# A sequence of four cross-attention layers: the order of SyncE's DMAs in a step turned round, and TensorE's waits written out

## The chip, the cores and the metric

The kernel runs on one core of a Trainium2 chip. The metric is the device time of one execution in microseconds. Before the change it is 2145.42, the median of three runs (2144.45 to 2145.77). The engines are TensorE (PE in the profile; PEld is its weight load), VectorE (DVE), ScalarE (ACT), GpSimd (POOL) and SyncE (SP), which issues nearly all DMAs here.

## The reference

For 64 batches, x (128 tokens x 160 channels) goes through four attention layers of 20 heads of 8 channels over 77 context tokens of 256 channels, each with an output projection, a bias and the residual. The names of the layers differ, their core is this:

```
q = heads(x @ Wq); k = heads(ctx @ Wk); v = heads(ctx @ Wv)
p = softmax(q k^T / sqrt(8))
x = merge(p v) @ Wout + bout + x
```

In the batches as they are drawn, the image tokens of layers 0 to 2 are empty. Layer 3 takes the last four of the 77 context tokens as image tokens, with keys and values of their own, and adds to their scores 0.5 times the cosine between `p @ text` (per head and token) and each image token:

```
qsem = l2norm(einsum('bhst,bte->bhse', probs_t, text))
fused = scores_ip + 0.5 * einsum('bhse,bne->bhsn', qsem, l2norm(ip))
x = merge(p v + (softmax(fused) * mask) v_ip) @ Wout + bout + x
```

## The kernel before

All work is a pipeline of units c, one unit for one layer of one batch: `layer(c) = c % 4`, `batch(c) = c // 4 - c % 4`. So four batches are in the pipeline at a time, each in another layer. The five engines run the same function `step(k, t)` for t from -10 to 271, each with its own list of pieces, in the order in which they are written. Steps 20 to 235 are a hardware loop of 9 turns with 24 steps each (six batches); the rest is written out before and after it. Engines meet only by semaphores: a piece waits until a counter has reached a threshold, which in the loop depends on k and so stands in a register that the engine computes.

What TensorE does in step t, in this order: scores(t) (line 743), which are 14 products of 32 rows each, packed four at a time into the array, one in each of four row groups (banks z of PSUM tile `ps_s`); the turned result of an older unit and the queries of the next (715, 722, 874); product(t-2) (818), exp(scores) times values; the output projection (885, 890); `turn_top(t)` (804), the transpose of the row maxima, the tops; `second(t-1)`; then turn_back (851) and, by step, the values, keys and gram matrices of coming batches. `second(t-1)` is `exponents` (774) for layers 0 to 2: the scores are computed again, transposed, with the tops as one more row of the queries, so that they come out reduced by their maximum. For layer 3 it is `turn` (790): 14 transposes of scores that VectorE has reduced and ScalarE has exponentiated.

The tops have to go from one tile to 20 rows of another, across partitions, and that is a DMA: ScalarE copies them out of PSUM (`top_t`, line 1013, semaphore `top_evac`), SP moves them with four small DMAs (`move_top`, line 585, `q_sb<-top_t`), and `exponents` waits for them (`top_ready`) one step later. `top_t` is a single tile: ScalarE writes the next tops into it only when the move of the last is over.

SP has these pieces, one list for all steps. By t % 4: at 0 `place_values` (568: four DMAs that put the values of a batch into rows, `v_rows`, wait for ScalarE's `vb_evac` of the step before), `next_x` (521, three DMAs), and the tops; at 1 the tops; at 2 `next_context` (515), `place_gram` (578: four DMAs, wait for VectorE's `g_evac`), `share_values` (554) and the tops; at 3, where no tops are, `store` (527, three DMAs). Every 24 steps `next_six` (542) and `save_values` (547, `v_dram<-v_six`). SP is in order: a piece that waits, or one that takes long to issue, holds all behind it. product waits for `v_rows` (`v_ready`), gram_wave (838) waits for the gram blocks eight and more steps later.

Of the kernel before, what the change touches and what calls it, by code (L numbers as in the profile page):

```python
# [8 lines left out]
B, S, C = 64, 128, 160  # L9
# [124 lines left out]
def topped(c):  # L134
    return exists(c) and layer(c) != L - 1
# [52 lines left out]
def e_values(t):  # L188
    return 0 <= values_batch(t) < B
# [6 lines left out]
def e_gram(t):  # L196
    return 0 <= gram_batch(t) < B
# [6 lines left out]
def e_six_load(t):  # L204
    return e_six(t + 10)
# [6 lines left out]
def e_share(t):  # L212
    return 0 <= last_batch(t) < B
# [13 lines left out]
def build(nc, a):  # L227

    ctx = ExitStack()
    with ctx:  # L230
# [277 lines left out]
        def _(sp):  # L508
            sp.wait_ge(setup, N_SET)

            def next_context(k, b, t):

                sp.wait_ge(k_psum, raised(k, e_keys, t - 5))
                at = b % NC * 2 * CX
                sp.dma_start(context[:, at:at + 2 * CX], of_batch(k, a["ctx"], b)).then_inc(ld_c[b % NC], 16)

            def next_x(k, b, t):

                sp.wait_ge(x_ready, raised(k, out, t - 4 + LAG))
                for to, source in parts(x_in[b % NX], of_batch(k, a["x"], b)):  # L520
                    sp.dma_start(to, source).then_inc(ld_x[b % NX], 16)
# [7 lines left out]
            def next_six(k, t):  # L529


                six = six_at(t + 10)
                n = min(NC, B - NC * six)
                sp.wait_ge(six_psum, raised(k, e_six, t))
                if k is None:
                    source = a["ctx"][NC * six:NC * six + n, :, :]
                else:
                    source = a["ctx"][bass.ds(k * NC + NC * six, n), :, :]
                source = source.rearrange("b p (a n) -> p a b n", a=2)
                to = ip_six[:, :].rearrange("p (a b n) -> p a b n", a=2, n=NIP)  # L540
                for kt in range(2):
                    sp.dma_start(to[:, kt, 0:n, :], source[:, kt, :, TXT:T]).then_inc(ld_six, 16)
# [44 lines left out]
                      .then_inc(top_ready[c % 3], 16)  # L587

            def step(k, t):
                if e_values(t - 1):  # L590
                    place_values(k, t - 1)
                if e_six_load(t):
                    next_six(k, t)
                if t % 4 == 2 and 0 <= (t + 10) // 4 < B:
                    next_context(k, (t + 10) // 4, t)
                if e_gram(t - 3):
                    place_gram(k, t - 3)
                if e_share(t - 1):
                    share_values(k, t - 1)
                if topped(t):  # L600
                    move_top(k, t)
                if t % 4 == 0 and 0 <= (t + 8) // 4 < B:
                    next_x(k, (t + 8) // 4, t)
                if e_six(t - 1):
                    save_values(k, t - 1)
                if ip(out_step(t - 1)):
                    store(k, t - 1)

            run(sp, step)
            store(None, T_END)  # L610
# [4 lines left out]
        def _(pe):  # L615
# [141 lines left out]
            def exponents(k, c):  # L757


                t = c + 1  # L760
                pe.wait_ge(top_ready[c % 3], raised(k, TOPPED_IN[c % 3], c, per=64, first=0))
                for j in range(2):
                    for kind in range(2):
                        for z in range(4):
                            if j >= groups_in(z):
                                if out(t):
                                    project_rest(k, t, kind)
                                continue
                            if j == kind == 0 and not topped(c + 1):
                                bank_read(k, c + 1, z)  # L770
                            n, _, at = chunk(kind, 2 * z + j)
                            lo, col = QUAD * z, j * GT + kind * FIRST
                            to = z * 512 + (2 * j + kind) * S
                            ins = pe.matmul(ps_s[0:n, to:to + S], k_blocks[c % 3][lo:lo + QUAD, col:col + n],  # L774
                                            q_sb[c % 3][lo:lo + QUAD, j * S:(j + 1) * S], start=True, stop=True)
                            if kind == 1 and j == groups_in(z) - 1:
                                ins.then_inc(e_psum, 1)

            def turn(k, c):

                pe.wait_ge(p_clear, raised(k, ip, c))
                if not exists(c + 1):
                    pe.wait_ge(s_sub, raised(k, ip, c, per=4))
                for i, z in enumerate(BANKS):
                    pe.wait_ge(x_exp, raised(k, ip, c - 1, per=4, more=i + 1))
                    for j in range(groups_in(z)):
                        for kind in range(2):
                            n, at, _ = chunk(kind, 2 * z + j)
                            to = z * 512 + (2 * j + kind) * S
                            ins = pe.transpose(ps_s[0:n, to:to + S], probs[:, at:at + n], ident[:, :])  # L790
                    ins.then_inc(e_psum, 1)
# [712 lines left out]
```

## Time and profile before

| | us |
|---|---|
| median of 3 runs | 2145.42 |
| the profiled execution | 2145.77 |
| its span | 2143.7 |
| TensorE busy | 2028.4 (95% of the span) |
| VectorE busy | 1480.5 (69%) |
| ScalarE busy | 1111.0 (52%) |
| GpSimd busy | 458.7 (21%) |
| DMA queue of SP | 16.0% of 16 engines' span |

The profile is that of one execution. Busy time is the time in which an engine has an instruction in work. Some instructions aren't counted as busy time and stand in no view: those that only wait for a semaphore or compute a register. "Idle before" is the time in which an engine had nothing in work ahead of an instruction, with what ended it. An issue of SP is the time for which the DMA instruction holds SP, not the transfer.

### The profile page before, as it was taken

The numbers are of one execution on the slowest core, as the hardware profiler recorded it, in microseconds if no ns is written. First come the engines' busy times: TensorE is split into PE (matmuls) and PEld (weight loads), VectorE is DVE, ScalarE is ACT, GpSimd is POOL, SyncE is SP. The second block draws the span as 40 slices with busy tenths as digits, with TensorE's granted clock in tenths as the row PEclk, the third lists the DMA queues.
The fourth block names the chain that finished last, engine by engine and source line by source line (L and its number), as shares of the span: only waits on it lengthen the run. The fifth ranks groups of instructions, "written<-read, shape, count | busy, mean of one in ns | idle before, by whom it ended". The sixth has DMA issues, their size and how long they took to land.

```text
span 2143.7 us, 76616 instructions
## 1 busy us (share of the span) xinstructions
PE 2028.4 (95%) x26906; PEld 1738.0 (81%) x26906; DVE 1480.5 (69%) x4449; ACT 1111.0 (52%) x2925; POOL 458.7 (21%) x870
## 2 busy tenths in 40 slices
PE   1799999999999999999999999999999999999976
PEld 1578888888888888888888888888888888888864
DVE  3247777777677677767767776777677777777764
ACT  0245555555555555555555554555555555555531
POOL 1112122222212222221221222222122222222210
PEclk9799999999999999999999999999999999999986
DMA  3111211111121211112111111211211121121000
GB/s 92 49 49 47 55 46 52 47 53 47 43 55 46 55 44 53 47 43 55 46 51 47 46 53 46 53 47 45 53 47 48 51 53 47 43 57 38 25 13 5
DMA packets 108584, 101.44 MB, mean 47 GB/s; under 512 B 42240, under 2 KB 84952, under 8 KB 108184
## 3 DMA queue, kind: packets, MB, share of 16 engines
q1 hardware_dynamic: 104556, 92.88, 16.0%
q8 instruction: 239, 3.92, 0.8%
q10 hardware_dynamic: 3628, 3.33, 0.6%
q14 instruction: 161, 1.32, 0.2%
HBM read 34.13 MB, written 5.41 MB: 18 GB/s over the span
## 4 chain that ended last, share of the span: by engine, by line
PE 92%; DVE 3%; issue 3%; SPq 1%; ACTq 1%; DMA 1%; ACT 1%; DVEq 0%; POOLq 0%; POOL 0%
PE ps_s L743 13%; PE ps_c L818 12%; PE ps_s L774 10%; PE ps_c L885 7%; PE ps_k L645 6%; PE ps_k L838 6%; PE ps_q L722 5%; PE ps_c L874 5%; PE ps_s L790 5%; PE ps_k L670 5%; PE ps_k L843 4%; PE ps_c L851 4%; PE ps_c L890 3%; PE ps_k L673 2%; PE ps_q L804 1%
## 5 line engine op out<-in xcount | busy, mean ns | idle before, releaser
L1133 DVE TENSOR_REDUCE top<-ps_s 128x6 f32<-128x462 f32 (+3 forms) x1024 | 511.1, 544 | 72.5 <-PE ps_s L743 63.2
L1028 ACT ACTIVATE p_t<-ps_s 116x512 f32<-116x512 f32 (+1 forms) x768 | 375.3, 544 | 65.8 <-PE ps_s L774 59.1
L743 PE MATMUL ps_s<-k_blocks,q_sb 32*128 32x231 f32 (+1 forms) x3584 | 322.6, 382 | 17.7 <-issue 15.8
L818 PE MATMUL ps_c<-p_t,v_rows 116*27 116x128 f32 (+1 forms) x7168 | 283.5, 280 | 6.0 <-ACT p_t L1028 5.2
L1358 POOL TENSOR_TENSOR k_blocks<-k_sb,mask_k 128x231 f32<-128x231 f32 x384 | 212.0, 573 | 261.0 <-PE ps_s L774 242.7
L743 PEld LDWEIGHTS ps_s<-k_blocks,q_sb 32*128 32x128 f32 x3584 | 218.1, 185 | 61.1 <-issue 23.5
L1173 DVE TENSOR_TENSOR weighted<-ps_k,probs 128x462 f32<-128x462 f32 (+1 forms) x256 | 142.3, 556 | 177.3 <-PE ps_k L843 175.3
L818 PEld LDWEIGHTS ps_c<-p_t,v_rows 116*27 116x27 f32 (+1 forms) x7168 | 211.3, 107 | 42.4 <-issue 19.8
L774 PE MATMUL ps_s<-q_sb,k_blocks 32*116 32x128 f32 (+1 forms) x5376 | 223.4, 285 | 16.8 <-DMA q_sb<-top_t 8.5
L1056 ACT ACTIVATE o_t<-ps_c 128x256 f32<-128x256 f32 x256 | 98.2, 384 | 254.5 <-PE ps_c L874 189.4
L774 PEld LDWEIGHTS ps_s<-q_sb,k_blocks 32*116 32x116 f32 (+1 forms) x5376 | 184.6, 177 | 48.2 <-issue 21.8
L1367 POOL TENSOR_TENSOR weighted<-weighted 128x720 f32<-128x720 f32 x64 | 92.9, 1451 | 599.0 <-DVE weighted L1173 599.0
L838 PE MATMUL ps_k<-gram,p_t 116*128 116x154 f32 x896 | 197.5, 302 | 3.1 <-DVE weighted L1173 3.1
L645 PE MATMUL ps_k<-context,wk 128*128 128x154 f32 (+1 forms) x1024 | 156.6, 295 | 40.1 <-DVE minus L1124 39.6
L885 PE MATMUL ps_c<-o_t,wo_lead 128*128 128x128 f32 x1024 | 184.1, 303 | 2.4 <-ACT o_t L1056 2.4
L885 PEld LDWEIGHTS ps_c<-o_t,wo_lead 128*128 128x128 f32 x1024 | 135.2, 192 | 54.9 <-issue 50.9
L645 PEld LDWEIGHTS ps_k<-context,wk 128*128 128x128 f32 x1024 | 140.5, 192 | 40.6 <-issue 40.5
L1186 DVE RECIPROCAL recip<-ps_c 128x21 f32<-128x21 f32 x256 | 75.7, 296 | 131.5 <-PE ps_c L851 127.5
L843 PE MATMUL ps_k<-gram,p_t 115*128 115x115 f32 (+1 forms) x896 | 165.3, 265 | 0.0
L890 PE MATMUL ps_c<-o_t,wo_tail 32*128 32x128 f32 x1024 | 163.5, 279 | 0.0
L1041 ACT ACTIVATE u_sb<-ps_c 128x256 f32<-128x256 f32 x256 | 98.1, 383 | 122.4 <-PE ps_c L818 122.4
L1013 ACT ACTIVATE top_t<-ps_q 20x128 f32<-20x128 f32 x192 | 51.0, 266 | 209.3 <-PE ps_q L804 202.1
(117 smaller groups left out, 3728.4 us busy)
## 6 DMA issues: line engine op xcount, KB each, us to landing
v_rows<-v_img SPq DMA_DIRECT2D x128, 227.4 KB
context<-in_ctx SPq DMA_DIRECT2D x64, 336.0 KB, 3.0
q_sb<-top_t SPq DMA_DIRECT2D x576, 6.0 KB
v_rows<-v_img SPq DMA_DIRECT2D x64, 115.2 KB
v_rows<-v_img SPq DMA_DIRECT2D x64, 112.2 KB
v_rep<-v_dram SPq DMA_DIRECT2D x64, 50.0 KB
q_sb<-top_t SPq DMA_DIRECT2D x192, 2.0 KB
gram<-g_img SPq DMA_DIRECT2D x64, 46.3 KB
```

The lines of the kernel that those rows point to most:

```text
L645: ins = pe.matmul(o[:, :, 0:n], w_rows(wk, l, kt, m, 128), cx_pair(p, kt, 0, n), start=kt == 0, stop=kt == 1)
L743: ins = pe.matmul(ps_s[:, z * 512 + j * GT:z * 512 + j * GT + n], q_sb[c % 3][lo:lo + QUAD, j * S:(j + 1) * S], k_blocks[c % 3][lo:lo + QU ...
L774: ins = pe.matmul(ps_s[0:n, to:to + S], k_blocks[c % 3][lo:lo + QUAD, col:col + n], q_sb[c % 3][lo:lo + QUAD, j * S:(j + 1) * S], start=Tr ...
L818: ins = pe.matmul(ps_c[t % 2][32 * (g % 4):32 * (g % 4) + UC, g // 4 * S:(g // 4 + 1) * S], v_rows[b % NC][0:n, v:v + UC], p_t[c % 3][0:n, ...
L838: pe.matmul(ps_k[:, to:to + 2 * T], p_t[c % 3][0:n, at:at + S], gram[b % NX][0:n, 0:2 * T], start=j == 0, stop=False, skip_group_check=True)
L843: ins = pe.matmul(ps_k[:, to:to + m], p_t[c % 3][0:n, at:at + S], gram[b % NX][0:n, 2 * T:2 * T + m], start=False, stop=True, skip_group_c ...
L885: pe.matmul(ps_c[(t - LAG) % 2][:, j * S:(j + 1) * S], o_rows(wo_lead, l, j), o_t[:, 0:S], start=j == 0, stop=False, skip_group_check=True)
L890: ins = pe.matmul(ps_c[(t - LAG) % 2][:, j * S:(j + 1) * S], o_rows(wo_tail, l, j)[TAIL:LEAD, :], o_t[TAIL:LEAD, S:2 * S], start=False, st ...
L1028: act.activation(to, source, ACT.Exp, scale=SCALE).then_inc(p_ready, 1)
L1133: dve.tensor_reduce(top[c % 2][:, z * BH:z * BH + m], s.rearrange("p (h t) -> p h t", t=T)[:, :, 0:n], AX.X, ALU.max).then_inc(s_top, 1)
L1173: dve.tensor_tensor(weighted[:, lo * T:hi * T], ps_k[:, 0:(hi - lo) * T], probs[:, lo * T:hi * T], ALU.mult).then_inc(w_ready, 1)
L1358: pool.tensor_tensor(k_blocks[c % 3][:, j * GT:(j + 1) * GT].rearrange("p (h t) -> p h t", t=T), keys_of(l, b // 2)[:, at:at + T].unsqueez ...
```

## The change

It has two parts. SP's list is written in another order: what loads ahead first, then the stores, then the tops, then the values, then the gram blocks. With that the gram blocks are placed one step after they are made and no longer three. On TensorE, `exponents` waits for `ot_evac` ahead of its block where there is an output step, and `bank_read` (before each of the four banks) is called in every unit, in `turn` too, where it was left out if `turn_top` had waited for the same tops just before.

```diff
--- before.py
+++ after.py
@@ -587,24 +587,24 @@
                       .then_inc(top_ready[c % 3], 16)
 
             def step(k, t):
+                if t % 4 == 2 and 0 <= (t + 10) // 4 < B:
+                    next_context(k, (t + 10) // 4, t)
+                if t % 4 == 0 and 0 <= (t + 8) // 4 < B:
+                    next_x(k, (t + 8) // 4, t)
+                if e_six_load(t):
+                    next_six(k, t)
+                if e_six(t - 1):
+                    save_values(k, t - 1)
+                if e_share(t - 1):
+                    share_values(k, t - 1)
+                if ip(out_step(t - 1)):
+                    store(k, t - 1)
+                if topped(t):
+                    move_top(k, t)
                 if e_values(t - 1):
                     place_values(k, t - 1)
-                if e_six_load(t):
-                    next_six(k, t)
-                if t % 4 == 2 and 0 <= (t + 10) // 4 < B:
-                    next_context(k, (t + 10) // 4, t)
-                if e_gram(t - 3):
-                    place_gram(k, t - 3)
-                if e_share(t - 1):
-                    share_values(k, t - 1)
-                if topped(t):
-                    move_top(k, t)
-                if t % 4 == 0 and 0 <= (t + 8) // 4 < B:
-                    next_x(k, (t + 8) // 4, t)
-                if e_six(t - 1):
-                    save_values(k, t - 1)
-                if ip(out_step(t - 1)):
-                    store(k, t - 1)
+                if e_gram(t - 1):
+                    place_gram(k, t - 1)
 
             run(sp, step)
             store(None, T_END)
@@ -758,6 +758,8 @@
 
 
                 t = c + 1
+                if out(t):
+                    pe.wait_ge(ot_evac, raised(k, out, t))
                 pe.wait_ge(top_ready[c % 3], raised(k, TOPPED_IN[c % 3], c, per=64, first=0))
                 for j in range(2):
                     for kind in range(2):
@@ -766,7 +768,7 @@
                                 if out(t):
                                     project_rest(k, t, kind)
                                 continue
-                            if j == kind == 0 and not topped(c + 1):
+                            if j == kind == 0:
                                 bank_read(k, c + 1, z)
                             n, _, at = chunk(kind, 2 * z + j)
                             lo, col = QUAD * z, j * GT + kind * FIRST
@@ -782,6 +784,7 @@
                 if not exists(c + 1):
                     pe.wait_ge(s_sub, raised(k, ip, c, per=4))
                 for i, z in enumerate(BANKS):
+                    bank_read(k, c + 1, z)
                     pe.wait_ge(x_exp, raised(k, ip, c - 1, per=4, more=i + 1))
                     for j in range(groups_in(z)):
                         for kind in range(2):
```

SP in steps 16 and 17, before. Each row is an instruction; what it waits for stands in brackets.

```order
L568 DMA v_rows<-v_img 77x756 [waits vb_evac]
L568 DMA v_rows<-v_img 39x756
L568 DMA v_rows<-v_img 38x756
L568 DMA v_rows<-v_img 77x756
L585 DMA q_sb<-top_t 6x2x128 [waits top_evac]
L585 DMA q_sb<-top_t 6x2x128 x2
L585 DMA q_sb<-top_t 2x2x128
L521 DMA x_in<-in_x 80x128 [waits x_ready]
L521 DMA x_in<-in_x 48x128
L521 DMA x_in<-in_x 32x128
L585 DMA q_sb<-top_t 6x2x128 [waits top_evac]
L585 DMA q_sb<-top_t 6x2x128 x2
```

And now, from the same step's tops on:

```order
L585 DMA q_sb<-top_t 6x2x128 [waits top_evac]
L585 DMA q_sb<-top_t 6x2x128 x2
L585 DMA q_sb<-top_t 2x2x128
L568 DMA v_rows<-v_img 77x756 [waits vb_evac]
L568 DMA v_rows<-v_img 39x756
L568 DMA v_rows<-v_img 38x756
L568 DMA v_rows<-v_img 77x756
L578 DMA gram<-g_img 77x154 [waits g_evac]
L578 DMA gram<-w_img 39x154
L578 DMA gram<-g_img 38x115
L578 DMA gram<-g_img 77x115
L585 DMA q_sb<-top_t 6x2x128 [waits top_evac]
```

The four v_rows stood ahead of the tops (L585, two rows and one) of their step; they and the four gram issues, which come from two steps later, stand now between the tops of step 16 and those of step 17. x_in has gone ahead of them all.

TensorE in the loop, a step with t % 4 == 1, from the transpose of the tops on, before (`top_ready2` is one of three semaphores for the tops' move):

```order
L804 MATMUL ps_q<-ident,top 20x128 [waits top_evac,q_evac]
L761 ISA
L774 MATMUL ps_s<-q_sb,k_blocks 116x128 [waits top_ready2]
L774 MATMUL ps_s<-q_sb,k_blocks 116x128 x3
L774 MATMUL ps_s<-q_sb,k_blocks 115x128 x4
L774 MATMUL ps_s<-q_sb,k_blocks 116x128 x3
```

And now:

```order
L807 MATMUL ps_q<-ident,top 20x128 [waits top_evac,q_evac]
L763 ISA [waits ot_evac]
L755 REGISTER_ALU [waits top_ready2]
L776 MATMUL ps_s<-q_sb,k_blocks 116x128 [waits s_top]
L755 REGISTER_ALU
L776 MATMUL ps_s<-q_sb,k_blocks 116x128 [waits s_top] x2
L755 REGISTER_ALU
L776 MATMUL ps_s<-q_sb,k_blocks 116x128 [waits s_top]
L776 MATMUL ps_s<-q_sb,k_blocks 115x128 x4
L776 MATMUL ps_s<-q_sb,k_blocks 116x128 x3
```

Register instructions stand now between the first, the second and the last bank of the block.

TensorE in the scores of the step after, before:

```order
L738 REGISTER_ALU [waits k_ready]
L743 MATMUL ps_s<-k_blocks,q_sb 128x231 [waits p_ready]
L738 REGISTER_ALU
L743 MATMUL ps_s<-k_blocks,q_sb 128x231 [waits p_ready] x2
L738 REGISTER_ALU
L743 MATMUL ps_s<-k_blocks,q_sb 128x154 [waits p_ready]
L743 MATMUL ps_s<-k_blocks,q_sb 128x231 x3
```

And now:

```order
L743 MATMUL ps_s<-k_blocks,q_sb 128x231 [waits p_ready,k_ready]
L743 MATMUL ps_s<-k_blocks,q_sb 128x231 [waits p_ready] x2
L743 MATMUL ps_s<-k_blocks,q_sb 128x154 [waits p_ready]
L743 MATMUL ps_s<-k_blocks,q_sb 128x231 x3
```

The thresholds are the same numbers as those in the block above, so that they are computed once, there, and no register instruction stands among the banks here.

## Rows read from the trace of the kernel before

**Rows 1.** The page, part 4, the chain: shares of the span by engine.

```profile
PE 92%; DVE 3%; issue 3%; SPq 1%; ACTq 1%; DMA 1%; ACT 1%; DVEq 0%; POOLq 0%; POOL 0%
```

**Rows 2.** The waits: engine line <- waited for: us in total, times, longest.

```profile
PE ps_s L774 <- DMA q_sb<-top_t: 8.5, 3, 5.9
...
SPq L568 <- ACT v_img L993: 446.6, 64, 31.3
```

**Rows 3.** The timeline of SP, one batch: start us, us, what [idle before].

```profile
997.02 3.25 SPq L568 DMA_DIRECT2D v_rows<-v_img  x4
1000.94 3.09 SPq L585 DMA_DIRECT2D q_sb<-top_t  x4
...
1007.81 3.07 SPq L585 DMA_DIRECT2D q_sb<-top_t  x4
...
1011.59 0.88 SPq L578 DMA_DIRECT2D gram<-g_img  x1
...
1013.36 1.49 SPq L578 DMA_DIRECT2D gram<-g_img  x2
...
1027.32 1.71 SPq L568 DMA_DIRECT2D v_rows<-v_img  x2
```

**Rows 4.** The timeline of TensorE, the same batch.

```profile
1012.61 1.07 PE L818 MATMUL ps_c<-p_t,v_rows 116*27 116x128 f32 x28
...
1015.33 0.81 PE L774 MATMUL ps_s<-q_sb,k_blocks 32*116 32x128 f32 x19
```

**Rows 5.** The timeline of the start, steps 4 and 12.

```profile
77.42 0.27 ACT L1013 ACTIVATE top_t<-ps_q 20x128 f32<-20x128 f32 x1 [1.07 <-PE ps_q L804]
...
78.21 3.72 SPq L585 DMA_DIRECT2D q_sb<-top_t  x4
...
83.22 0.94 PEld L774 LDWEIGHTS ps_s<-q_sb,k_blocks 32*116 32x116 f32 x28 [1.52 <-DMA q_sb<-top_t]
...
86.20 1.92 PE L818 MATMUL ps_c<-p_t,v_rows 116*27 116x128 f32 x28 [1.74 <-ACT p_t L1028]
...
134.04 3.09 SPq L585 DMA_DIRECT2D q_sb<-top_t  x4
...
138.50 0.81 PE L774 MATMUL ps_s<-q_sb,k_blocks 32*116 32x128 f32 x19
```

**Rows 6.** The timeline of a batch in which v_six is saved.

```profile
313.52 3.08 SPq L585 DMA_DIRECT2D q_sb<-top_t  x4
...
323.07 0.35 SPq L547 DMA_DIRECT2D v_dram<-v_six  x1
...
327.39 0.81 PE L774 MATMUL ps_s<-q_sb,k_blocks 32*116 32x128 f32 x19
```

**Rows 7.** Line 521: issues, min/median/max in ns, first and last start.

```profile
L521 SPq DMA_DIRECT2D x_in<-in_x x192: 315/350/1682, 13.5 to 1942.9; - x192
```

**Rows 8.** Windows: busy us of each engine, TensorE clock, DMA share, GB/s.

```profile
1003.00:1004.00 1.00, 1.00 (x18) 0.84 (x20) 0.90 (x5) 0.48 (x1) 0.76 (x3) 1.00 0.30 96
```

**Rows 9.** The timeline of the start, ScalarE and TensorE, steps 8 to 14.

```profile
104.27 0.27 ACT L1013 ACTIVATE top_t<-ps_q 20x128 f32<-20x128 f32 x1 [1.20 <-PE ps_q L804]
...
116.45 2.00 PE L774 MATMUL ps_s<-q_sb,k_blocks 32*116 32x128 f32 x28
...
144.22 1.14 PE L774 MATMUL ps_s<-q_sb,k_blocks 32*116 32x128 f32 x28
```

**Rows 10.** Windows, the columns of rows 8: after the tops of step 4.

```profile
86.00:90.00 4.00, 3.80 (x56) 3.24 (x56) 0.00 (x0) 0.82 (x3) 0.00 (x0) 0.50 0.33 92
```

**Rows 11.** The timeline: ScalarE's exponents, and weight loads of L743 in narrow windows.

```profile
1008.11 1.96 ACT L1028 ACTIVATE p_t<-ps_s 116x256 f32<-116x256 f32 x4 [0.33 <-PE ps_s L774]
...
1010.12 0.18 PEld L743 LDWEIGHTS ps_s<-k_blocks,q_sb 32*128 32x128 f32 x1
...
1010.12 0.27 PEld L743 LDWEIGHTS ps_s<-k_blocks,q_sb 32*128 32x128 f32 x2
...
1026.62 0.20 PEld L743 LDWEIGHTS ps_s<-k_blocks,q_sb 32*128 32x128 f32 x4
```

## Prediction

> **What bounds the kernel now.** I read the page's chain first: the reader is to see that 92% of the path to the end is TensorE work, and that next to nothing of it is DMA or SP [rows 1]. So a step's length is the length of TensorE's row of instructions in it, and anything that makes TensorE late is paid in full. Next the two lists of waits. TensorE waits for the move of the head tops (`q_sb<-top_t`) 3 times in the whole run, 8.5 us together; the DMA queue of SyncE, on the other hand, waits 446.6 us for ScalarE before it moves the values [rows 2]. So SP arrives early at the values and has them issued before the tops of the same step exist. Third, SP's own rows over one batch, that is four steps, which take 30.3 us (v_rows at 997.02, then at 1027.32) [rows 3]. Each DMA costs SP some 0.8 us to issue whatever its size: four of v_rows 3.25 us, four of gram 3.26 us (1011.59 to 1014.85), four of q_sb 3.07 to 3.09 us. SP is a busy serial engine here, and it is its order that the change turns round. Fourth, TensorE's rows beside these [rows 4].
>
> **SP, the steady part.** Name the steps by t mod 4. Step 0 now: v_rows issued before the tops are ready; tops of step 0 at 1000.94; x_in; tops of step 1 at 1007.81, as soon as ScalarE has them; the gram blocks wait until step 2. After: x_in first (its wait is long over), tops of step 0 still at 1000.94 (they wait for ScalarE, not for v_rows: there is a gap of 0.67 us between, [rows 3]), then v_rows and gram in a row, and only then the tops of step 1. From 1000.94: 3.09 + 3.25 + 3.26 and 0.2 for the gaps between gives 9.8 us, so tops of step 1 are issued from 1010.75 on and not from 1007.81: 2.9 us later. They are needed by L774 of step 2, at 1015.33 [rows 4], 14.39 us after 1000.94. How long is it from the first of the four issues to a matmul that waits for them? The start shows it: 134.04 to 138.50, 4.46 us; or 78.21 to 83.22, 5.01 us, where the four issues take 3.72 us instead of 3.09 [rows 5]. So they are there at 9.8 + 4.46 = 14.28 us against a need at 14.39. Cover: 0.11 us, where it was 3.0. That is the place from which I argue.
>
> The usual batch thus costs nothing by this sum, or a few tenths if I am 0.2 us off. Two things go over the edge. (a) The step in which v_six is saved has v_dram moved ahead of the tops, 0.35 to 0.42 us of issue [rows 6], and in that same batch the need comes earlier, 327.39 - 313.52 = 13.87 us [rows 6]: late by 14.28 + 0.45 - 13.87 = 0.86 us, in 10 batches after the start: 8.6 us, say 8. (b) An issue on SP now and then takes far longer: x_in has a median of 350 ns and a maximum of 1682 [rows 7]. I see no cause in the views. About every second batch has one, between v_rows and x_in, where it hurts nobody. The new row from q_sb to gram to q_sb is where SP issues without pause, so I put a third to a half of them there, at 0.6 us beyond the cover: 58 batches / 2 x 0.35 to 0.6 gives 6 to 17; I take 10. Its bounds: 0 if they all stay at x_in, 58 x 0.6 = 35 if every batch has one.
>
> **SP, the start.** While the pipeline fills the steps are short and the cover isn't there. Here v_rows have their own customer, product (L818). They are issued until 1000.27 and the DMA engines are still at 30% in 1003 to 1004 [rows 8], so I count 3.7 us from the last issue to landed. Step 4: its tops are ready at 77.42 + 0.27, go out from 77.73 rather than 78.21, and v_rows follow them instead of leading: 77.73 + 3.1 + 3.3 + 3.7 = 87.8 against L818 at 86.20, late by 1.6 [rows 5]. Step 0 by the same sum: 0.7. From step 8 on there is gram too: the tops of step 9 are there at 104.54 + 14.28 = 118.8, L774 wants them at 116.45: 2.4. Step 12, with v_dram: 134.04 + 14.73 = 148.8 against 144.22: 4.6. Step 16 by the same sum: 1.3 [rows 5, 9]. Sum of the five 10.6 us. In addition the granted clock: it is 0.50, the lower of the two levels (1.2 GHz), in 86 to 90, after a wait of TensorE for the tops (83.22) and another for p_t (86.20); L818 costs 1.92 us there and 1.07 at 2.4 GHz [rows 4, 5, 10]. A new wait of 4.6 us in the middle of the start gives one more such stretch, some 3 us; bounds 0 and 7. Start: 14.
>
> **TensorE's added waits.** All of them are met when they are reached: `ot_evac` was waited for in project_out, `s_top` in turn_top, just ahead. What they cost is instructions. In the unrolled parts they ride on matmuls or stand as an instruction of their own before the block. In the loop (216 steps, 54 batches) the threshold is a register: the register work that stood among the four matmuls of L743 moves ahead of and between those of L774. The trace shows what such an instruction costs where TensorE's queue has run dry: in L743 the bank at 1010.12 waits for p_t, a register instruction follows, and one load of 0.18 us and the next end 0.27 after 1010.12, so the second starts 0.09 later; at 1026.62, with nothing to wait for, four of them take 0.20 together, 0.02 between first and last [rows 11]. In L774 of steps 1 and 2 the row before it has only one small transpose, and two register instructions stand between the banks: the last bank, z = 3, starts 2 x 0.08 = 0.16 late. ScalarE's first exponent waits for just that bank (ScalarE starts at 1008.11 and is busy for 1.96 us, to 1010.07), and L743's bank at 1010.12 waits for ScalarE [rows 11]. So 0.16 goes through to the path, against 0.08 won in L743, where the registers are gone: +0.08 per step, 2 x 54 batches of the loop: 9 us. Bounds: -9 (the queue never runs dry before L774, and only the gain stays) and +18 (no gain). Step 3 has no register among its banks before or after. Step 0 (L790, 14 transposes one after the other) has its added ones behind a filled queue: nothing.
>
> The Trainium skill has two rules here. Perfetto Trace Analysis, "Identifying Dependency Chains", says that an instruction that waits on several engines may get separate semaphore instructions put in front of it; by this rule the first matmul of each L774 block has one or two more ahead of it, which makes my 0.16 rather 0.2 and the sum some 4 us more. DMA: Bandwidth & Descriptors, "Rules for kernel authors", says to issue a DMA early and wait for it late, which hides its fixed cost; by this rule gram, issued two steps earlier and waited for two batches later, is free, and it is the second rival below. The trace agrees that gram's transfer is free; it does not agree that its issue is, since each holds SP some 0.75 to 0.88 us [rows 3].
>
> **The sum.** The profiled execution took 2145.77 us, 0.35 above the median of 2145.42, span 2143.7. Start +14, saving steps +8, long issues +10, register instructions +9: +41, less 1 for the median: about 2186 us.
>
> **The rivals.**
> 1. Forecast, 50%: as above, 2186; its own range 2168 to 2205.
> 2. The steady part is untouched, 24%: the 0.11 us holds, the long issues stay outside, registers net to nothing. For it: the tops in the steady rows have 3 us of cover today, and the estimate of 4.46 was taken in the start. Against it: the saving steps. Start 14 and saving 8: 2167; without the clock's stretch 2164.
> 3. Every batch is late, 14%: if the tops need 5.0 us and not 4.46 (as 78.21 to 83.22), each of 58 batches waits 0.45 us more: 2186 + 26 = 2212.
> 4. Faster, 8%: the tops no longer queue behind v_rows. This decides if v_rows are not missed at L818 (landing in 2 us rather than 3.7) and long issues no longer fall on the tops: steps 0, 4, 8 win up to 0.6 us each by the earlier issue and 0.6 by the long issue that is no longer theirs, 3 us, and L743 wins 0.08 x 108 = 9: 2134 to 2143. Against it: step 12 must then also be met, for which I see no way.
> 5. Nothing is to be seen, 4%: the SP order nets out.
>
> A measurement of this kernel tells 0.2% (4 us) from no change. The range for 8 times in 10: 2155 to 2216. It holds cases 1 to 3 but for the far end of the third. Faster by over 0.2% 0.08, within 0.2% 0.05, slower 0.87.
>
> **What would show it.** TensorE's waits: L776 (L774 before) waiting for `q_sb<-top_t` tens of times rather than 3; if 3 to 10 times, rival 2; if nearly every batch, rival 3. SP's rows: tops of step 1 starting 9.8 us after those of step 0. The start: L776 of step 14 waits for over 4 us near 145, and TensorE's clock falls there. L743: four banks within 0.02 us where it now has 0.08 between the last two, and z = 3 of L776 some 0.16 behind z = 0. The prediction is wrong if the time is under 2155: then tops reach TensorE sooner than 4.4 us after their first issue, or SP issues the eight DMAs in less than their 6.5 us.

## The result: 2.9% slower, and where the profile after shows it

The changed kernel takes 2207.8 us (median of four runs, 2201.11 to 2215.38) against 2145.6 us before: a ratio of 1.0288, 95% interval 1.0268 to 1.0309, or 62 us. The forecast was 2186 us with a range up to 2216. The sign and the place (SyncE's new order) came out; of the four terms of the sum one was about right and three were off, one of them to the other side.

First the chain of the changed kernel, engines and then lines, shares of the span:

```profile
PE 58%; SPq 29%; DMA 5%; issue 5%; DVE 2%; ACT 1%; ACTq 1%; POOLq 0%; DVEq 0%; POOL 0%
SPq L585 12%; SPq L578 9%; SPq L568 7%; PE ps_c L821 7%; PE ps_s L743 7%; PE ps_s L776 7%; PE ps_c L888 5%; PE ps_k L670 5%; DMA q_sb<-top_t 4%; PE ps_k L645 4%; PE ps_q L722 3%; PE ps_c L877 3%; PE ps_c L893 3%; PE ps_k L841 3%; PE ps_c L854 2%
```

Where TensorE held 92% of it before [rows 1], the queue of SyncE now holds 29%: the tops (L585), gram (L578), v_rows (L568). TensorE has not become faster; the chain leaves it wherever it waits for something that SyncE issued late. Which waits these are, with total us, times and longest, in the changed kernel: the first two rows are from 0 to 245.6 us (called the start here), the third is from 245.6 to 1969.3 (called the loop).

```profile
PE ps_c L821 <- DMA v_rows<-v_img: 14.4, 4, 5.1
PE ps_s L776 <- DMA q_sb<-top_t: 10.9, 6, 4.6
...
PE ps_s L776 <- DMA q_sb<-top_t: 29.6, 46, 1.5
```

Before there were three waits for the tops, 8.5 us, all in the start, and none for v_rows [rows 2]. To split the 62 us, take the L722 of step 25, five steps into the hardware loop, and that of step 241, which is 216 steps (the length of the loop) later, in the kernel before and then in the changed one (start us, us, engine, line):

```profile
223.58 0.61 PE L722 MATMUL ps_q<-x_work,wq_lead 128*128 128x128 f32 x4
1912.13 0.61 PE L722 MATMUL ps_q<-x_work,wq_lead 128*128 128x128 f32 x4
```

```profile
245.67 0.61 PE L722 MATMUL ps_q<-x_work,wq_lead 128*128 128x128 f32 x4
1969.33 0.61 PE L722 MATMUL ps_q<-x_work,wq_lead 128*128 128x128 f32 x4
```

The start costs 245.67 - 223.58 = 22.1 us, the loop (1969.33 - 245.67) - (1912.13 - 223.58) = 35.1 us, and the drain (what follows step 241) the rest of the span's 62.1 (2205.8 against 2143.7), 4.9 us. These are single executions; the stretch up to the loop, with the same code, differs by up to 3 us from one trace to the next.

One batch of the loop in the changed kernel, SyncE and the two blocks of L776 that need the tops:

```profile
1071.43 3.07 SPq L585 DMA_DIRECT2D q_sb<-top_t  x4
1074.54 3.20 SPq L568 DMA_DIRECT2D v_rows<-v_img  x4
1077.79 0.76 SPq L578 DMA_DIRECT2D gram<-g_img  x1
...
1078.60 1.66 SPq L578 DMA_DIRECT2D gram<-w_img  x1
...
1080.30 1.50 SPq L578 DMA_DIRECT2D gram<-g_img  x2
...
1081.92 3.12 SPq L585 DMA_DIRECT2D q_sb<-top_t  x4
...
1086.15 0.27 ACT L1016 ACTIVATE top_t<-ps_q 20x128 f32<-20x128 f32 x1 [1.39 <-DMA q_sb<-top_t]
1086.29 0.83 PEld L776 LDWEIGHTS ps_s<-q_sb,k_blocks 32*116 32x116 f32 x22 [0.53 <-issue]
1086.30 1.03 PE L776 MATMUL ps_s<-q_sb,k_blocks 32*116 32x128 f32 x22 [0.26 <-DMA q_sb<-top_t]
```

The reader is to see the row without a gap, and in it one issue that is twice as long as its neighbours: gram's second, 1.66 us. In [rows 3] all four gram issues are of one size. The tops of step 1 go out 1081.92 - 1071.43 = 10.49 us after those of step 0, where the forecast had 9.8, and L776 starts 14.87 us after that point instead of 14.39. Line 578 over the whole run, the kernel before and then the changed one (ns, min/median/max):

```profile
L578 SPq DMA_DIRECT2D gram<-w_img x64: 780/787/793, 114.4 to 2055.9; - x64
```

```profile
L578 SPq DMA_DIRECT2D gram<-w_img x64: 788/1619/1694, 118.4 to 2114.2; - x64
```

It is not now and then, as the forecast had it, but in 62 of the 64 batches. In these 62 the issue starts 4.0 to 4.7 us after the first of v_rows and ends 5.6 to 6.1 us after it (median 5.71); the other two, at the end of the run, stand over 20 us behind v_rows and take 0.80 and 0.79 us.

Not every batch waits for that. Of the 54 batches of the loop 46 have a wait of L776 for the tops: nine of 1.40 to 1.48 us in the batches with a v_dram, 13.0 us together, and 37 of 0.25 to 0.83 us, 16.6 us together (0.45 on average). With these 29.6 us TensorE is also busy 5.2 us longer in the loop (1676.11 against 1670.95).

### The profile page after: what moved, and what is told of

The parts are those of the page before. It is cut to its first block, busy times and chain, and to the rows that moved or that the text cites. A ratio compares the mean times of both kernels' runs of the same rounds, so it can differ in the third digit from the quotient of the medians.

```text
span 2205.8 us, 77022 instructions
## 1 busy us (share of the span) xinstructions
PE 2044.7 (93%) x26906; PEld 1748.2 (79%) x26906; DVE 1475.7 (67%) x4449; ACT 1102.0 (50%) x2925; POOL 459.4 (21%) x870
## 3 DMA queue, kind: packets, MB, share of 16 engines
q1 hardware_dynamic: 104556, 92.88, 15.5%
## 4 chain that ended last, share of the span: by engine, by line
PE 58%; SPq 29%; DMA 5%; issue 5%; DVE 2%; ACT 1%; ACTq 1%; POOLq 0%; DVEq 0%; POOL 0%
SPq L585 12%; SPq L578 9%; SPq L568 7%; PE ps_c L821 7%; PE ps_s L743 7%; PE ps_s L776 7%; PE ps_c L888 5%; PE ps_k L670 5%; DMA q_sb<-top_t 4%; PE ps_k L645 4%; PE ps_q L722 3%; PE ps_c L877 3%; PE ps_c L893 3%; PE ps_k L841 3%; PE ps_c L854 2%
## 5 line engine op out<-in xcount | busy, mean ns | idle before, releaser
L1031 ACT ACTIVATE p_t<-ps_s 116x512 f32<-116x512 f32 (+1 forms) x768 | 364.0, 547 | 96.6 <-PE ps_s L776 91.2
L743 PE MATMUL ps_s<-k_blocks,q_sb 32*128 32x231 f32 (+1 forms) x3584 | 306.4, 376 | 16.9 <-issue 15.2
L821 PE MATMUL ps_c<-p_t,v_rows 116*27 116x128 f32 (+1 forms) x7168 | 283.6, 280 | 16.8 <-DMA v_rows<-v_img 14.4
L776 PE MATMUL ps_s<-q_sb,k_blocks 32*116 32x128 f32 (+1 forms) x5376 | 234.2, 285 | 51.6 <-DMA q_sb<-top_t 40.5
L776 PEld LDWEIGHTS ps_s<-q_sb,k_blocks 32*116 32x116 f32 (+1 forms) x5376 | 196.0, 177 | 87.5 <-issue 60.8
L821 PEld LDWEIGHTS ps_c<-p_t,v_rows 116*27 116x27 f32 (+1 forms) x7168 | 210.9, 107 | 53.3 <-DMA v_rows<-v_img 15.6
L743 PEld LDWEIGHTS ps_s<-k_blocks,q_sb 32*128 32x128 f32 x3584 | 210.7, 185 | 52.3 <-issue 23.2
L645 PE MATMUL ps_k<-context,wk 128*128 128x154 f32 (+1 forms) x1024 | 157.8, 297 | 41.0 <-DVE minus L1127 40.5
```

What stands on the lines that cost most here:

```text
L645: ins = pe.matmul(o[:, :, 0:n], w_rows(wk, l, kt, m, 128), cx_pair(p, kt, 0, n), start=kt == 0, stop=kt == 1)
L743: ins = pe.matmul(ps_s[:, z * 512 + j * GT:z * 512 + j * GT + n], q_sb[c % 3][lo:lo + QUAD, j * S:(j + 1) * S], k_blocks[c % 3][lo:lo + QU ...
L821: ins = pe.matmul(ps_c[t % 2][32 * (g % 4):32 * (g % 4) + UC, g // 4 * S:(g // 4 + 1) * S], v_rows[b % NC][0:n, v:v + UC], p_t[c % 3][0:n, ...
L1031: act.activation(to, source, ACT.Exp, scale=SCALE).then_inc(p_ready, 1)
```

## The experiments

Each ratio is against runs of the kernel before, made on the same chip beside it (their medians are 2147.3 to 2148.6 us); edits are against the changed kernel unless said otherwise.

**The two halves of the change.** SyncE's order alone (the PE part of the diff undone):

> SyncE's new order alone; TensorE's instructions as in the kernel before. Theory A (SyncE's row makes the tops of the step t mod 4 = 1 late): nearly all of the loss stays. TensorE's waits for q_sb are 52 times 40.5 us with the change and 3 times 8.5 us before; with the start's 21 us that makes 2200 to 2207 us, and L774 waits for q_sb some 50 times. Rival B (TensorE's added register and semaphore instructions carry a good part of it, my forecast had 9 us for them): 2190 to 2197 us.

2200.9 us, ratio 1.0251 (1.0237 to 1.0265). TensorE's waits alone (SyncE's `step` as before):

> TensorE's added waits alone; SyncE's order as before. Theory A: the steady part of the changed kernel grew by 35.5 us, of which 30 us are waits for q_sb, so at most 6 us is left for these instructions: 2146 to 2152 us, 3 waits for q_sb. Rival B: 2155 to 2165 us (my forecast: 2155). Rival C (they cost nothing or save, since L743 loses its register instructions): 2140 to 2146 us.

2147.6 us, ratio 0.9994 (0.9982 to 1.0005), which excludes the 9 us of the forecast. So SyncE's order alone brings 52 us, and TensorE's part alone nothing that can be seen. Some 7 us lie between SyncE's order alone and the whole change, and the two intervals just miss each other (1.0265 and 1.0268); the two profiled executions are only 1.4 us apart (spans 2204.4 and 2205.8). Whether the two parts cost more together than each for itself stays open.

Why TensorE's part nets out is in its rows, a step with t % 4 == 1 and the scores of the next, the kernel before and then TensorE's part alone:

```profile
1007.33 0.81 PE L774 MATMUL ps_s<-q_sb,k_blocks 32*116 32x128 f32 x19
...
1008.42 0.44 PE L851 MATMUL ps_c<-ident,u_sb 128*128 128x128 f32 x2
...
1009.75 1.13 PE L743 MATMUL ps_s<-k_blocks,q_sb 32*128 32x231 f32 x12
...
1011.25 0.61 PE L722 MATMUL ps_q<-x_work,wq_lead 128*128 128x128 f32 x4
```

```profile
1009.51 1.01 PE L776 MATMUL ps_s<-q_sb,k_blocks 32*116 32x128 f32 x21
...
1010.80 0.44 PE L854 MATMUL ps_c<-ident,u_sb 128*128 128x128 f32 x2
...
1012.13 0.89 PE L743 MATMUL ps_s<-k_blocks,q_sb 32*128 32x231 f32 x10
...
1013.48 0.61 PE L722 MATMUL ps_q<-x_work,wq_lead 128*128 128x128 f32 x4
```

From the first matmul of `exponents` to turn_back it is 1.29 us instead of 1.09, from the first of the scores to the queries 1.35 instead of 1.50, and both are the medians of the loop's batches: 0.20 us lost, 0.15 won. In the next step (t % 4 == 2) the exponents keep their 1.09 us. So both effects of the forecast are there, but the loss comes once in a batch and not twice, and the gain is nearly as large. (In the changed kernel, where TensorE has waited for the tops in the next step, both come a second time: exponents 1.29 instead of 1.09 us, the scores behind them 1.48 instead of 1.63.)

**Gram or values.** Gram's four issues back at their old place:

```
+    if e_gram(t - 3):
+        place_gram(k, t - 3)
     if topped(t):
         move_top(k, t)
...
-    if e_gram(t - 1):
-        place_gram(k, t - 1)
```

> The change, but the four gram issues go back to their old place, two steps later and ahead of the tops of that step. Theory A: SyncE's row between the tops of steps 0 and 1 shrinks from 10.5 to 6.5 us and these are early again by over 3 us; the waits for q_sb in the steady part (47 times, 29.9 us) are gone, the start keeps a part of its loss (v_rows behind the tops): 2160 to 2175 us. And the second gram issue, 1.62 us in the changed kernel, is 0.79 again. Rival B (it is v_rows behind the tops that costs, as such): 2190 us or more.

2154.9 us, ratio 1.0042 (1.0029 to 1.0055), less than the 2160 to 2175 expected. The loop has no wait of TensorE for the tops left, and gram's second issue has a median of 777 ns. With gram out of the row between the two sets of tops the kernel is 53 us faster than the changed one, though v_rows still stand behind the tops. The other way round, v_rows ahead of the tops again and gram where the change has it:

```
+    if e_values(t - 1):
+        place_values(k, t - 1)
     if t % 4 == 2 and 0 <= (t + 10) // 4 < B:
...
-    if e_values(t - 1):
-        place_values(k, t - 1)
```

> The change, but the four v_rows issues go back to the head of the step, ahead of the tops; gram stays at t - 1, behind the tops of step 0. Theory A: the row between the tops of steps 0 and 1 is 3.1 + 3.9 us, so the steady waits for q_sb are gone; the start loses its waits of L821 for v_rows and keeps those that gram makes: 2155 to 2170 us. If the second gram issue is long because v_rows stand right before it, it is 0.79 us here; if it is long for another reason, it stays 1.62 us. Rival: gram itself in this place is the cost, then 2190 us or more.

2168.2 us, ratio 1.0106 (1.0090 to 1.0122), at the upper end of what was expected. The loop's waits for the tops are not all gone, as the theory had it: 29 are left, 8.6 us together, and the start has four, 15.5 us. Here gram's second issue is short (median 787 ns), and something else is long. SyncE in this kernel:

```profile
1073.71 3.26 SPq L568 DMA_DIRECT2D v_rows<-v_img  x4
...
1077.25 2.77 SPq L521 DMA_DIRECT2D x_in<-in_x  x3
...
1080.14 3.13 SPq L585 DMA_DIRECT2D q_sb<-top_t  x4
...
1083.31 0.83 SPq L578 DMA_DIRECT2D gram<-g_img  x1
1084.19 0.79 SPq L578 DMA_DIRECT2D gram<-w_img  x1
```

Three issues of x_in take 2.77 us where they took 1.37 before (at 1004.30): the change of order has moved the long issue to whoever is second behind v_rows. The tops stand right behind it. That gave the theory for the next kernels: a DMA issued some 4 us after the first of v_rows is held until some 5.7 us after it. In the changed kernel's batch above, 1078.60 + 1.66 - 1074.54 = 5.72; here 1080.02 or earlier less 1073.71, at most 6.3.

**What holds the issue.** First half the bytes of each row, in five of six batches of the loop (`m` is `n // 2` there; the other half of the values is not moved):

```
-    for to, source in ((v_rows[b % NC][0:T, 0:n], v_img[0][:, :]),
+    for to, source in ((v_rows[b % NC][0:T, 0:m], v_img[0][:, 0:m]),
```

> The change, but in the loop each v_rows DMA moves half of each row's bytes (as many rows, 1512 bytes instead of 3024) for five of six batches; the other half of the values is left out. What it tells: in all traces so far the 6th DMA that SyncE issues after the first of v_rows takes 1.2 to 1.9 us if it begins 3.8 to 4.7 us after that first one, and ends some 5.7 us after it, be it gram's second or x_in's second. Theory A (SyncE is held until the bytes of v_rows are moved): the second gram issue is 0.79 us in five of six batches, the tops of step 1 go out some 0.8 us earlier, and their 0.5 us of wait per batch goes: 2175 to 2185 us. Theory B (it is held by the number of rows that are queued): it stays 1.62 us and the time stays near 2205 us.

2189.1 us, ratio 1.0185 (1.0162 to 1.0209): 19 us better than the changed kernel, somewhat less than expected. SyncE and L777 (L776 elsewhere) in it:

```profile
1223.07 3.08 SPq L586 DMA_DIRECT2D q_sb<-top_t  x4
1226.20 3.21 SPq L569 DMA_DIRECT2D v_rows<-v_img  x4
1229.45 0.77 SPq L579 DMA_DIRECT2D gram<-g_img  x1
...
1230.26 0.77 SPq L579 DMA_DIRECT2D gram<-w_img  x1
...
1231.07 1.55 SPq L579 DMA_DIRECT2D gram<-g_img  x2
1232.73 3.12 SPq L586 DMA_DIRECT2D q_sb<-top_t  x4
...
1237.53 0.81 PE L777 MATMUL ps_s<-q_sb,k_blocks 32*116 32x128 f32 x19
```

The held issue is 0.77 us, the tops of step 1 start 9.66 us after those of step 0, and L777 has no wait in front of it: 14.46 us after 1223.07, where 14.39 was the need. This is the batch that the forecast had described: without the hold the row is within 0.14 us of its 9.8, and the tops are not late. In 42 of the 45 narrowed batches gram's second issue takes 0.77 us, and 16 waits for the tops are left between 250 and 1900 us (10.7 us): nine in the batches with a v_dram and six in the batch behind one.

Then half of the rows at full width (38, 19, 19 and 38 rows instead of 77, 39, 38 and 77; the other rows are not moved):

> The change, but in the loop each v_rows DMA moves half of its rows at full width for five of six batches; the other rows are left out. Theory A (bytes): short, as with half the width, 2175 to 2185 us. Theory B (number of rows queued): short here and only here. Theory C (it is the place in the row, the sixth issue after v_rows whatever they carry): 1.62 us in both and no gain in time.

2412.0 us, ratio 1.1228 (1.1205 to 1.1252). No theory had this. With the same half of the bytes the transfers became slower, not faster. Three microseconds, from 0.5 to 0.7 us after SyncE begins the first of v_rows, the changed kernel and then this one (busy times, clock, DMA share, GB/s):

```profile
1075.00:1078.00 3.00, 2.98 (x44) 2.44 (x42) 2.90 (x9) 1.31 (x4) 0.00 (x0) 1.00 0.41 127
```

```profile
1214.00:1217.00 3.00, 3.00 (x65) 2.65 (x60) 2.54 (x7) 1.15 (x5) 0.00 (x0) 1.00 0.10 30
...
PE ps_c L823 <- DMA v_rows<-v_img: 153.4, 49, 5.2
```

The DMA engines' share is 0.10 instead of 0.41, and TensorE waits 49 times for v_rows. A share of 0.10 is as much as 1.6 of the 16 engines at work, one of 0.41 as much as 6.6, and per engine at work that is 19 GB/s in both (30 / 1.6 and 127 / 6.6). By this estimate the engines were not slower; fewer of them had work. Which counts of rows spread over many engines I did not test. SyncE is held here too. Gram's second issue mostly begins 4.4 us after the first of v_rows in the halved batches, takes 1.3 to 1.4 us (in some 0.9 to 1.05) and mostly ends 5.7 to 5.8 us after it, where it ended in the changed kernel (5.71). So the hold does not go by the bytes issued as such, and its end does not move with the speed of the transfers (127 and 30 GB/s): of the two ways to halve the bytes, the narrower rows end it and the fewer rows do not. What exactly SyncE waits for stays open.

Is it gram's own? Gram ahead of v_rows:

```
-    if e_values(t - 1):
-        place_values(k, t - 1)
     if e_gram(t - 1):
         place_gram(k, t - 1)
+    if e_values(t - 1):
+        place_values(k, t - 1)
```

> The change with gram's four issues ahead of the four of v_rows. If the hold belongs to the DMA that comes second after v_rows, gram's second issue is 0.79 us now and the tops of step 1, which come next, have a second issue of about 1.6 us in most batches; they come no earlier. If it belongs to gram's second DMA itself, that one stays at 1.62 us. v_rows land some 3 us later than with the change, and L821 needs them 11.67 us after the tops of step 0 began while they would land 13.5 us after: a wait for v_rows in every batch beside that for the tops, 2230 to 2300 us.

```profile
1270.14 3.08 SPq L585 DMA_DIRECT2D q_sb<-top_t  x4
...
1273.34 0.85 SPq L578 DMA_DIRECT2D gram<-g_img  x1
1274.23 0.79 SPq L578 DMA_DIRECT2D gram<-w_img  x1
1275.07 1.49 SPq L578 DMA_DIRECT2D gram<-g_img  x2
1276.60 3.12 SPq L568 DMA_DIRECT2D v_rows<-v_img  x4
1279.84 3.87 SPq L585 DMA_DIRECT2D q_sb<-top_t  x4
...
1284.95 1.08 PE L821 MATMUL ps_c<-p_t,v_rows 116*27 116x128 f32 x28 [2.50 <-DMA v_rows<-v_img]
```

As expected of the hold: gram's second is 0.79, and the tops, now next behind v_rows, take 3.87 us for four where 3.12 is usual (3.5 to 3.9 in all 50 batches where they directly follow). The time was not: 2401.7 us, ratio 1.1187 (1.1158 to 1.1217), far above 2230 to 2300. L821 starts 14.81 us after the tops of step 0, not 13.5: v_rows are there 5.2 us after their last issue ends. All 64 batches wait for them, 157.7 us, and on top TensorE's granted clock has a mean of 0.95 between 300 and 1900 us, where the changed kernel has 1.00: a stall of 2.5 us in a batch costs a stretch at the lower level too.

**A shorter row.** Gram one step later (`place_gram(k, t - 2)` behind the tops of step 1):

> The change with gram's four issues one step later, behind the tops of step 1 instead of ahead of them. The row between the two sets of tops is then 6.5 us. Theory: no wait for the tops in the steady part and none in the start beyond those of v_rows, so the time is that of the kernel with gram at its old place (2155 us), 2150 to 2165 us. If gram between other sets of tops (here those of steps 1 and 2) hurts as well, 2175 us or more.

2157.0 us, ratio 1.0040 (1.0021 to 1.0059). The loop has no wait for the tops; the 8 us that are left are the start's, where the L722 of step 20 stands 10.9 us later than before in the two traces (196.69 against 185.75).

**Start and loop apart.** The new order only up to the loop, and only from the loop on (`step_new if t < T0 else step_old`, and the reverse):

> SyncE's new order only in the steps before the loop; in the loop and after it the order as before. TensorE as with the change. Theory: the first step of the loop stands 22 us later with the change than before, and this loss belongs to the start alone: 2148 + 20 to 24 us, 2166 to 2172 us. The loop's waits for q_sb are gone. Rival: the loss in the start is partly given back in the loop (what waits there now doesn't wait then): 2150 to 2162 us.

> SyncE's new order from the loop's first step on; the start as before. Theory: 0.5 us per ordinary batch and 1.6 per batch in which v_six is saved, together the 35 us that the loop grew, and 1 to 4 us in the drain: 2182 to 2190 us; the second gram issue is 1.62 us in nearly every batch. Together with the kernel with the new order in the start alone the two losses add up to the whole change's 60 us.

2168.5 us, ratio 1.0097 (1.0081 to 1.0114), and 2186.6 us, ratio 1.0177 (1.0158 to 1.0195): 21 and 39 us, together 60 of the 62. Nothing of the start's loss is given back later.

**v_dram behind the tops.** `save_values` moved behind `move_top`:

> The change, but v_dram is issued behind the tops of its step instead of ahead of them. In the changed kernel the batches in which v_six is saved are longer by 1.63 us than before where the ordinary ones are longer by 0.5. Theory: 0.45 us of the 1.1 us between is v_dram's issue and the earlier need is the rest (14.64 against 13.87 us), so this kernel wins back 0.45 us in 9 to 10 batches, 4 to 5 us: about 2200 to 2204 us. Rival: without v_dram ahead the saving batch is an ordinary one again, 10 us won: 2194 to 2198 us. Second rival: nothing, since the same queue is only emptied in another order: 2205 to 2209 us.

2201.3 us, ratio 1.0253 (1.0234 to 1.0271). That is 6.5 us less than the changed kernel, with intervals of some 4 us to either side, so the time alone decides little. The trace does: L776's waits in the batches with a v_dram are 0.9 us now (0.90, 0.87, 0.92, 0.92 in the first four) where they were 1.4 to 1.5. About 0.5 us of each was the issue of v_dram, and the rest stays: the first theory.

**An attempt at a better start**, from the kernel before: two of v_rows' issues, the tops, then the other two, only ahead of the loop.

```
+    split = t < T0 and e_values(t - 1) and topped(t)
     if e_values(t - 1):
-        place_values(k, t - 1)
+        place_values(k, t - 1, slice(0, 2) if split else slice(0, 4))
...
         move_top(k, t)
+    if split:
+        place_values(k, t - 1, slice(2, 4))
```

> The kernel before, with one edit: in the start, where v_rows and tops fall into the same step, SyncE issues two of the four v_rows DMAs, then the tops, then the other two. Theory: the tops go out when ScalarE has them and their second issue, which is the sixth after v_rows in the kernel before and takes 1.3 us there (at 53.64, 79.06, 105.57), is 0.75; v_rows land 3 us later, which the 3.6 us of slack before L818 just covers. Gain 0.5 to 1.1 us in each of steps 0, 4 and 8, with what the clock adds 2 to 6 us: 2143 to 2147 us. Rival: L818 waits for v_rows instead, up to 1 us a step, and the time is the same or 2 to 6 us more.

2155.0 us, ratio 1.0031 (1.0016 to 1.0045), 7 us more: the rival in kind, and a little over its 2 to 6 us. SyncE and L821 in it:

```profile
74.62 1.64 SPq L568 DMA_DIRECT2D v_rows<-v_img  x2
77.39 3.12 SPq L585 DMA_DIRECT2D q_sb<-top_t  x4
80.56 1.56 SPq L568 DMA_DIRECT2D v_rows<-v_img  x2
82.17 2.68 SPq L521 DMA_DIRECT2D x_in<-in_x  x3
84.89 3.12 SPq L585 DMA_DIRECT2D q_sb<-top_t  x4
...
86.28 1.92 PE L821 MATMUL ps_c<-p_t,v_rows 116*27 116x128 f32 x28 [3.54 <-DMA v_rows<-v_img]
```

The tops do go out earlier and in 3.12 us instead of 3.72 [rows 5], but L821 waits 3.54 us where it waited 1.74 for p_t: v_rows are there 86.28 - 82.12 = 4.2 us after the last issue, and the slack I had counted was not there. x_in now takes the long issue (2.68 us, 1.33 before), and the tops of step 5 behind it go out at 84.89 instead of 83.55. No order that I tried beats the kernel before.

## Why the prediction came out as it did, step by step

**Bound and place: right.** TensorE's row is the path, SyncE issues the late data, and the loss sits in L776 waiting for the tops of step 1. The forecast named 0.11 us of cover as the place to argue from; the half-width kernel, in which the tops are just not late at 14.46 us, fits that.

**SyncE's row, 9.8 us: the step that failed.** "3.09 + 3.25 + 3.26" took gram's four issues at the durations that they have two steps later, where no v_rows stand close ahead of them. Behind v_rows the second takes 1.62 us, and the row is 10.49. The usual batch waits 0.45 us, not nothing, and this in 46 of 54 batches. In the sum, "long issues +10" stands where 46 times 0.45 = 21 us belonged; the half-width kernel, which takes the hold out of five of six batches, gives 19 us back. The same thing was in the trace of before, three times in the start: 3.72 us for four tops right behind v_rows against 3.09 [rows 5], and I had used the figure, but for a rival's latency and as chance. I wrote "I see no cause in the views"; asking what had been issued 4 us earlier would have shown the pattern. So it was the third rival's case, "every batch is late", to which 14% had been given and whose 2212 us is nearer than the 2186 of the likeliest, though not by its mechanism: from the first issue of the tops to L776 it is 1086.30 - 1081.92 = 4.38 us, as the forecast had it (4.46), not 5.0. The time lies above the likeliest case's own range (2168 to 2205) and inside the wide one, and there the 9 us for TensorE's instructions helped, which were not to be found: without them the forecast would have been 2177.

**Saving steps, +8: right.** The nine waits of 1.40 to 1.48 us are 1.0 us longer each than the usual 0.45: 9 us. About half is v_dram's issue, as the kernel with v_dram behind the tops shows, and half the earlier need.

**The start, +14: undersized.** The start-only kernel costs 21 us. The waits up to 245.6 us in the changed kernel: L821 for v_rows 14.4 us, of which two had been waits for p_t of 1.74 us [rows 5]; L776 for the tops 10.9 against 8.5. Net 14.4 - 3.5 + 10.9 - 8.5 = 13.3 us, where the forecast had 10.6. Two things under it were off. The landing of v_rows was taken as 3.7 us after the last issue; to L821 it is 5.0, 4.4, 4.4 and 4.1 us in steps 0, 4, 8 and 12. And late v_rows were counted in steps 0 and 4 alone: in steps 8 and 12 L821 waits as well, 2.73 and 2.12 us. The single wait of over 4 us near 145 us did not come; there are two of 2.12 and 2.34 us at 156 and 161 us, and the longest new ones are those for v_rows in steps 0 and 4.

```profile
94.66 1.92 PE L821 MATMUL ps_c<-p_t,v_rows 116*27 116x128 f32 x28 [4.46 <-DMA v_rows<-v_img]
```

The rest is mostly the clock. The same instructions up to L722 of step 25, the kernel before and then the changed one:

```profile
0.00:223.58 223.58, 160.60 (x1895) 132.36 (x1896) 95.76 (x316) 80.53 (x214) 34.47 (x75) 0.92 0.22 60
```

```profile
0.00:245.67 245.67, 168.79 (x1896) 138.30 (x1896) 95.68 (x316) 80.63 (x214) 34.51 (x75) 0.87 0.19 52
```

TensorE is busy 168.8 us with them instead of 160.6, at a granted clock of 0.87 instead of 0.92: 8.2 us, where I had taken 3 within 0 to 7. With 13.3 us of waits, and 0.9 by which the setup ahead of step 0 differs between the two executions (a wait of 40.5 against 39.6 us), that is the start's 22. I had counted one more stretch at 1.2 GHz, for the single longest wait; in windows of ten us the kernel before has 0.50 in one (60 to 70) and nothing else under 0.66, while the changed kernel has 0.50 in 60 to 80, 0.58 in 90 to 100, 0.61 in 120 to 130 and 0.50 in 160 to 170 us, each window with or right behind a wait of TensorE of over 2 us.

**TensorE's instructions, +9: wrong.** The loss of 0.16 us in L774 is there, 0.20 measured, but with TensorE's part alone only in step 1, and the gain in the scores behind it is 0.15 us, not 0.08. The measured net is nothing, within the bounds of -9 and +18 that the step gave.

**The drain, nothing: missed by 5 us.** The loop-only kernel has them too (236.8 us from the L722 of step 241 to its end, against 231.6 before). TensorE has no wait for the tops there; 3 of the 5 us are in its busy time (199.9 against 196.8). The cause stays open.

**The rule on early issue** (the Trainium skill, DMA: Bandwidth & Descriptors, "Rules for kernel authors": issue early and wait late). By it gram two steps earlier would be free. No run here shows a wait of TensorE for gram; but with gram out of the row between the two sets of tops the kernel is 53 us faster (2154.9 against 2207.8). The measurements decide: with tops to follow on the same queue, the issue was not free here.

Corrected sum: start 22, the usual lateness 21 (46 times 0.45 us), the saving steps 9, TensorE busy longer in the loop 5, its added instructions 0, drain 5: 62 us. That it meets the measured 62 is no test, since the terms are read from the same two traces. The 5 us of longer busy time are not TensorE's new instructions: the kernel with SyncE's order alone has them too (1675.9 us).

## What to carry to other kernels

An in-order DMA issuer is a resource with a row of its own: add up its issues between two deadlines before anything is moved in there, and take their durations from rows in which they stand behind the same neighbours. Where cover is a tenth of a microsecond, call the step late, not met. And when some issues of a trace are twice as long as their likes, list what was issued before each of them; a pattern there is worth more than a mean over "long ones".

## What the runs showed of the hardware

In the changed kernel a DMA that SyncE issued 4.0 to 4.7 us after the first of the four v_rows (3024-byte rows, 231 of them) was held until 5.6 to 6.1 us after it: gram's second, median 1.62 us instead of 0.79. In other orders the same place held x_in (2.77 us for three instead of 1.37) or tops (3.87 us for four instead of 3.12). With 1512-byte rows the hold was gone; with half as many rows of full width, which moved at 30 GB/s instead of 127, it ended at the same time as with all. Half as many rows at full width cost 204 us over the changed kernel: by the shares, 1.6 engines' worth of work in parallel instead of 6.6 (an estimate), so the counts of rows (38 and 19 instead of 77, 39 and 38) mattered more than the bytes. From the end of the last v_rows issue to the matmul that waits for it, it was 4.1 to 5.2 us in three kernels. In TensorE's part alone, the instructions put ahead of and between the banks of a block made it 0.20 us longer in one step of four and no longer in the next, and the scores that were rid of theirs became 0.15 us shorter.
